# Shared expert's rows stored bare, the normalised input added beside the expert blocks, rows scattered ahead of most conversions

**Profiler page.** One profiled execution on the slowest core, in us unless ns is written; L12 is line 12 of the kernel. 1 busy time (PEld: TensorE's weight loads), 2 busy tenths in 40 slices (PEclk: granted clock), 3 DMA queues, 4 the chain that ended last, 5 costly groups with the idle time before them and its releaser, 6 DMA issues. The chain is left out here.

```text
span 3266.7 us, 38103 instructions; the slowest of 8 cores (3225.7 to 3266.7 us)
## 1 busy us (share of the span) xinstructions
PE 2429.3 (74%) x14226; PEld 1388.4 (43%) x14226; DVE 607.4 (19%) x821; ACT 841.5 (26%) x1280; POOL 779.0 (24%) x740
## 2 busy tenths in 40 slices
PE   4888788666811821499977899999579969599950
PEld 2434333233300300244644567676336636366630
DVE  2465655453000000000000000000000000000017
ACT  2266666522100200022111213222112212122212
POOL 6133333153003000000012332241124112143212
PEclk8999999888965965799988999999789989799985
DMA  9999999375997999713365312515761574711138
GB/s 173 122 119 117 119 119 124 99 259 182 114 128 176 117 119 114 123 33 110 129 206 206 130 40 72 207 53 216 146 123 34 117 148 103 147 56 27 40 120 304
DMA packets 131984, 415.90 MB, mean 127 GB/s; under 512 B 54768, under 2 KB 55264, under 8 KB 115168
## 3 DMA queue, kind: packets, MB, share of 16 engines
q0 software_dynamic: 78032, 285.78, 49.6%
q1 hardware_dynamic: 53776, 127.68, 12.0%
HBM read 1476.51 MB, written 174.59 MB: 505 GB/s over the span
## 5 line engine op out<-in xcount | busy, mean ns | idle before, releaser
L934 PE MATMUL p<-ringB,h 128*128 128x512 bf16 x2944 | 685.1, 394 | 98.3 <-DMA ringB<-wr,widl 98.2
L914 PE MATMUL p<-xT,ringA 128*128 128x256 bf16 x5888 | 674.2, 279 | 82.6 <-DMA ringA<-wr,widl 82.6
L964 ACT ACTIVATE h<-p,b1g 128x256 bf16<-128x256 f32 x736 | 350.5, 476 | 1226.1 <-PE p L914 1226.1
L914 PEld LDWEIGHTS p<-xT,ringA 128*128 128x128 bf16 x5888 | 587.7, 100 | 170.9 <-issue 87.7
L899 PE MATMUL p<-ringB,h 128*128 128x512 bf16 x1024 | 244.3, 403 | 339.1 <-DVE misc L1113 339.1
L934 PEld LDWEIGHTS p<-ringB,h 128*128 128x128 bf16 x2944 | 294.5, 101 | 462.9 <-issue 154.0
L444 ACT ACTIVATE et<-pS,cst 128x1024 bf16<-128x1024 f32 (+1 forms) x320 | 325.1, 1079 | 172.0 <-PE pS L397 137.1
L899 PEld LDWEIGHTS p<-ringB,h 128*128 128x128 bf16 x1024 | 104.4, 103 | 477.2 <-issue 371.1
L953 ACT ACTIVATE h<-p,bs_sb 128x512 bf16<-128x512 f32 x128 | 88.0, 689 | 658.6 <-PE p L876 658.6
L1107 DVE COPY xT<-pT 128x1024 bf16<-128x1024 bf16 x46 | 31.8, 691 | 1097.7 <-PE pT L863 1097.7
L876 PE MATMUL p<-xT,ringA 128*128 128x512 bf16 x1024 | 225.2, 383 | 4.7 <-ACT h L953 3.4
(11 more groups left out here) (146 smaller groups left out, 1550.3 us busy)
## 6 DMA issues: line engine op xcount, KB each, us to landing
wxe<-wr POOLq DMA_DIRECT2D x20, 4096.0 KB, 167.6
hs<-misc SPq DMA_DIRECT2D x92, 256.0 KB, 2.4
wsh<-wr POOLq DMA_DIRECT2D x4, 4096.0 KB, 171.9
xs<-zeros SPq DMA_DIRECT2D x46, 256.0 KB, 84.4
xT<-xs SPq DMA_DIRECT2D x23, 512.0 KB, 4.3
xres<-x SPq DMA_DIRECT2D x16, 512.0 KB, 6.7
x2d<-x2o SPq DMA_DIRECT2D x16, 512.0 KB, 3.7
ringA<-wsh SPq DMA_DIRECT2D x8, 1024.0 KB, 8.5
```

Source lines behind the costliest of these rows:

```text
L914: mm = pe.matmul(p1[i % 3][:, 0:BT], wslot(c)[:, (oc % 4) * 1024 + k * 128:(oc % 4) * 1024 + k * 128 + 128], xbT[b % 2][:, k * BT:(k + 1) ...
L934: mm = pe.matmul(p2[v % 4][:, :], h[:, kc * BT + t * 128: kc * BT + t * 128 + 128], wslot(c)[:, k8 * 512:(k8 + 1) * 512], start=(kc == 0), ...
L964: act.activation(out=h[:, oc * BT:(oc + 1) * BT], in_=p1[i % 3][:, 0:BT], func=AF.Silu, bias=b1g[b % 2][:, oc:oc + 1]).then_inc(h_rdy, 1)
```

**Old kernel.**

| what (core 3, the slowest of the profiled execution) | us |
|---|---|
| median of the runs | 3266.69 |
| the profiled execution: its own time / its span | 3268.22 / 3266.7 |
| spans of the eight cores | 3225.7 to 3266.7 |
| positions written (`pos_i`, last VectorE copy starts) | 861.5 |
| first unit evacuated / second / third | 892.0 / 910.6 / 1038.4 |
| DMA share of 1200 to 1350, with 116 to 118 GB/s | 0.99 to 1.01 |
| DMA share of 1400 to 1450, with 22 GB/s | 0.07 |
| PE busy in 1200 to 1350 / in 1400 to 1600 | 27.6 of 150 / 200 of 200 |
| stores of units 16 and 17 start at | 1443.7, 1450.6 |
| store of unit 24, last store of the shared expert's units start at | 1554.2, 1603.4 |
| first store of an expert block's result | 1643.9 |
| DMA share of 1800 to 2000, 2200 to 2600, 2600 to 3000, 3000 to 3130 | 0.22, 0.50, 0.50, 0.09 |
| store of a block's result to `hs`, to landing: min / median / max | 2.0 / 2.4 / 15.1 |
| PE waits for weights (`ringA`, `ringB`) from 1700 to 3130 | 70.3 and 93.1 |

**Computes.**

```python
x = _layernorm(x + attention(x))                      # layer norm after the residual
# feed-forward, tokens xf (2048 x 1024 for one core), 8 experts, 2 chosen for each token
gates = softmax(relu(xf @ Wr1 + br1) @ Wr2 + br2)
tg, ti = top_k(gates, 2); tg = softmax(tg / 2)
out = silu(xf @ Ws1 + bs1) @ Ws2 + bs2                # shared expert, hidden width 4096
for e in range(8):
    h = silu(xf @ We1[e] + be1[e]) @ We2[e] + be2[e]
    out = out + sum(tg * (ti == e)) * h
x = _layernorm(x + out)
```

**Change tried.** The unit is copied out of PSUM to `half` and stored to `acc` without its base; VectorE, not SyncE, waits for the store that used the buffer before. The rows of 128 tokens are completed later: in each of the first 16 expert blocks SyncE loads 512 KB of `x2d` and 512 KB of `acc` into two buffers `mg` in the part of `xT` that is no longer used, VectorE adds them, and SyncE stores 512 KB back to `acc`. On GpSimd one quarter of expert 3's conversion stays ahead of the scatter of the rows; three quarters move behind it.

```diff
--- before.py
+++ after.py
@@ -704,6 +704,7 @@
         xg = [xT[:, i * 2048:(i + 1) * 2048] for i in range(2)]
         xbT = [xT[:, 4096 + i * 2048:4096 + (i + 1) * 2048] for i in range(2)]
         b2g = [xT[:, 8192 + i * 2048:8192 + (i + 1) * 2048].bitcast(F32) for i in range(2)]
+        mg = [xT[:, 12288 + i * 2048:12288 + (i + 1) * 2048].bitcast(F32) for i in range(2)]
         half = [misc[:, i * 512:(i + 1) * 512] for i in range(4)]
         xrow = [half[2].bitcast(BF16), half[3].bitcast(BF16)]
 
@@ -722,7 +723,9 @@
         pos_rdy = sem("pos_rdy")
         xrow_ld = [sem("xrow_ld0"), sem("xrow_ld1")]
         xrow_sc = [sem("xrow_sc0"), sem("xrow_sc1")]
-        base_ld = [sem("base_ld0"), sem("base_ld1")]
+        mg_ld = [sem("mg_ld0"), sem("mg_ld1")]
+        mg_rdy = sem("mg_rdy")
+        mg_st = sem("mg_st")
         acc_st = [sem("acc_st0"), sem("acc_st1")]
         h_mm = sem("h_mm")
         h_rdy = sem("h_rdy")
@@ -748,11 +751,6 @@
                         sp.wait_ge(xrow_sc[tt % 2], 32 * (tt // 2))
                     sp.dma_start(out=xrow[tt % 2], in_=x2h[tt * 128:(tt + 1) * 128, :]).then_inc(xrow_ld[tt % 2], 16)
 
-                def base(u):
-                    tt, dh = u // 2, u % 2
-                    sp.dma_start(out=half[u % 2], in_=x2d[tt * 128:(tt + 1) * 128, dh * 512:(dh + 1) * 512]
-                                 ).then_inc(base_ld[u % 2], 16)
-
                 def gx(b):
                     if b >= 2:
                         sp.wait_ge(xg_mm, 2 * (b - 1))
@@ -761,8 +759,6 @@
                                  ).then_inc(xg_ld[b % 2], 16)
 
                 sp.wait_ge(pos_rdy, 1)
-                base(0)
-                base(1)
                 for tt in range(NT):
                     row(tt)
                 for u in range(32):
@@ -774,12 +770,18 @@
                         sp.wait_ge(xrow_sc[0], 32 * 8)
                         sp.wait_ge(xrow_sc[1], 32 * 8)
                         gx(0)
-                    if u + 2 < 32:
-                        sp.wait_ge(acc_st[u % 2], 16 * (u // 2 + 1))
-                        base(u + 2)
+                for i in range(2):
+                    sp.wait_ge(acc_st[i], 16 * 16)
                 for b in range(NB):
                     if b + 1 < NB:
                         gx(b + 1)
+
+                    if b < NT:
+                        rows = slice(b * 128, (b + 1) * 128)
+                        if b > 0:
+                            sp.wait_ge(mg_st, 16 * b)
+                        sp.dma_start(out=mg[0], in_=x2d[rows, :]).then_inc(mg_ld[0], 16)
+                        sp.dma_start(out=mg[1], in_=acc[rows, :]).then_inc(mg_ld[1], 16)
                     for dh in range(2):
                         for t in range(2):
                             v = 4 * b + 2 * dh + t
@@ -787,17 +789,19 @@
                             sp.wait_ge(y_ev, v + 1)
                             sp.dma_start(out=hs[r0:r0 + 128, dh * 512:(dh + 1) * 512],
                                          in_=half[v % 4]).then_inc(y_st[v % 4], 16)
+                    if b < NT:
+                        sp.wait_ge(mg_rdy, b + 1)
+                        sp.dma_start(out=acc[b * 128:(b + 1) * 128, :], in_=mg[1]).then_inc(mg_st, 16)
                 for i in range(4):
                     sp.wait_ge(y_st[i], 16 * NB)
-                for i in range(2):
-                    sp.wait_ge(acc_st[i], 16 * 16)
+                sp.wait_ge(mg_st, 16 * NT)
 
             @blk.gpsimd
             def _(pool):
 
                 for c in range(8, 16):
                     pool.wait_ge(ws_ld[c], 16)
-                cast_expert(pool, 3)
+                cast_quarter(pool, 3, 0)
                 pool.wait_ge(pos_rdy, 1)
                 for tt in range(NT):
                     pool.wait_ge(xrow_ld[tt % 2], 16 * (tt // 2 + 1))
@@ -807,6 +811,8 @@
                                 ap=pos_i[:, n * 16 + tt: n * 16 + tt + 1], axis=0),
                             in_=xrow[tt % 2], in_offset=None).then_inc(xrow_sc[tt % 2], 16)
 
+                for q in range(1, 4):
+                    cast_quarter(pool, 3, q)
                 cast_expert(pool, 4)
                 cast_expert(pool, 5)
 
@@ -1107,10 +1113,12 @@
                     dve.tensor_copy(out[:, :, t * 128:(t + 1) * 128],
                                     pT.rearrange("p (k s) -> p k s", k=8)).then_inc(xb_ev, 1)
 
+                dve.wait_ge(pos_rdy, 1)
                 for u in range(32):
-                    dve.wait_ge(base_ld[u % 2], 16 * (u // 2 + 1))
+                    if u >= 2:
+                        dve.wait_ge(acc_st[u % 2], 16 * (u // 2))
                     dve.wait_ge(s_mm, u + 1)
-                    dve.tensor_tensor(half[u % 2], p2[u % 4][:, :], half[u % 2], ALU.add).then_inc(s_ev, 1)
+                    dve.tensor_copy(half[u % 2], p2[u % 4][:, :]).then_inc(s_ev, 1)
                     if u in (27, 29):
                         turned(0, (u - 27) // 2)
                 for b in range(NB):
@@ -1129,6 +1137,10 @@
                             dve.wait_ge(y_mm, 16 * b + 8 * dh + 7 + t)
                             dve.tensor_tensor(half[v % 4], p2[v % 4][:, :],
                                               b2g[b % 2][:, dh * 512:(dh + 1) * 512], ALU.add).then_inc(y_ev, 1)
+                    if b < NT:
+                        dve.wait_ge(mg_ld[0], 16 * (b + 1))
+                        dve.wait_ge(mg_ld[1], 16 * (b + 1))
+                        dve.tensor_tensor(mg[1], mg[0], mg[1], ALU.add).then_inc(mg_rdy, 1)
 
 
     with ExitStack() as ph:
```

**Predicted.** The hardware queue beside the conversions, not TensorE, was taken to bound the shared expert between 900 and 1360 us. A gain of 165 us there, less about 20 us for merges, gave 3122 us, between 3085 and 3190.

**After the run.** Run time went down by 4.5%.

The changed kernel took 3119.39 us (median; 3118.41 to 3124.16), the kernel before 3266.69 us beside it (3265.71 to 3273.76): the ratio is 0.9546, with a 95% interval of 0.9526 to 0.9566, so about 148 us less. The forecast was 3122 us. The profiled execution has a span of 3122.6 us, on core 4; the cores span 3086.7 to 3122.6.

A forecast was written before the change was run, and what follows sets the result against it.

The forecast's parts named there:

- With the load gone each unit should cost half of 48.2, 24 us: Shared expert under the conversions: a unit's load and store take 48.2 us in order; the store alone should take 24.
- The scatter can start when the positions are there: GpSimd: scatter starts at 862, not 933.6, and ends near 922, not 1035; third unit at about 925 for 1038.
- The conversions end where they did, near 1365: Weight conversions: eleven quarters from 924 at 40 us each end near 1365, with unit 21 out, against unit 10 before.
- The last group's first layer done by 1370, the shared expert's end near 1435: Shared expert on TensorE: first layer through at about 1370, eight units need 55 us more; end near 1435 for 1602.
- little more than 190 can be had: Limit on the shared expert's gain, forecast at 165 us: block 0's weights wait for the conversions, allowing little over 190.
- The scatter's 110 us of head start: Shared expert: with the scatter moved, the third unit was to come at about 925 instead of 1038.
- Only the part beside weight switches counts, about 20 us: Expert blocks: 16 merges move 25 MB, 77 us of DMA time, of which about 20 us beside weight switches is lost.
- The strongest way to a slower kernel: Expert blocks: 1 MB merge loads starve beside weight gathers and hold VectorE, 12 us in each of 16 blocks; 3290 us; slower 0.03.
- its two halves: The shared expert's gain of 165 us and the merges' price of about 20 us in the expert blocks.

**Why the prediction was right.**

The main cause of the 148 us is the pace of the shared expert's units beside the weight conversions. In the kernel before each unit needs a 256 KB load and a 256 KB store in SyncE's queue, and while the conversions keep the DMA engines full these take 48 us together, against 6.9 us for the unit's matmuls at full clock. With the load gone a unit takes 20.9 us. That alone, with the scatter left late, brings the shared expert's end forward by 123 us; with the scatter moved too it is 196 us (medians of the cores). Merging the normalised input later costs 39 us of it in the expert blocks (1592 us with the merges, 1553 without).

- *"With the load gone each unit should cost half of 48.2, 24 us"*: right in kind, 3 us too high. The Trainium skill, "DMA: Bandwidth & Descriptors", section "Queues, rings and completion order", says that each DMA engine takes turns between its queues, a packet at a time. The trace agrees: in 360 us under the conversions the changed kernel's two queues moved 2476 and 2475 packets. An estimate from these numbers: with 16 engines a turn of both queues takes 2.33 us (16 times 360 over 2475), a store of 262,144 bytes has 144 packets (4.50 MB over 2476 is 1,817 bytes each), nine for an engine, and so takes 20.9 us, a load and a store 41.9. So the 48.2 us held some 6 us in which the hardware queue had nothing ready (1425 packets to 1655). They were halved with the rest, but two stores in flight hide them: with one store in flight the pace is 28.3 us.
- *"The scatter can start when the positions are there"*: right, 862.4 for the forecast 862; it ends at 930 (922 forecast), and the third unit comes at 930 (925).
- *The conversions end where they did, near 1365*: the weight gather that waits for all of them starts at 1368.
- *The last group's first layer done by 1370, the shared expert's end near 1435*: this term was mis-sized. (1370 and the 55 us for the last eight units make 1425; the forecast does not say what the other ten are.) The layer was done at 1342 on core 4, at 1280 on the earliest core, and the end came at 1402 in the median, 33 us earlier than forecast. With the faster pace the queue was nearly three units further, and the whole layer hid under the conversions.
- *The weights of block 0 wait for the conversions, so "little more than 190 can be had"*: the measured 196 us is at this limit, but another wait is met first. Four units on, TensorE reaches the transposes of block 0's rows, and on every core it waits there for their load, 4 to 50 us. This load stands in SyncE's queue behind the store of unit 24 and lands as the conversions end; the shared expert's end follows 30 to 31 us later on each core. On core 1:

```profile
1368.90 1.01 PE L869 MATMUL pT<-identb_s,xT 128*128 128x128 bf16 x8 [47.33 <-DMA xT<-xs]
```

- The scatter's 110 us of head start and the faster pace were forecast together, and the runs show that they have to be: moving the scatter without dropping the load gave 7 us of shared end; dropping the load without moving the scatter gave 123; both gave 196. At 48 us for a unit a head start of 100 us is two units; at 21 us it is nearly five, enough to bring the 55 us of the last group's first layer under the conversions.
- *"Only the part beside weight switches counts, about 20 us"*: the place was right, the size was not, and the forecast has no working for it. The run without the merges puts it at 39 us of the blocks (33 us of the kernel's time). TensorE's waits for weights fell from 216 to 183 us in it, and all of that in the seven blocks that wait for weights; the other nine with a merge lost nothing.
- *The strongest way to a slower kernel, merge loads that starve and hold VectorE for 12 us in each block*: it did not happen. On no core does the profile show a wait of VectorE for a merge's loads; its waits in the blocks are for TensorE (on core 4 1076 us for the transposes, 371 us for the second layer).

The errors, some 31 us on the gain and 19 to 24 us on the price, cancel. That the sum hit the time within 3 us is luck; its two halves did not.

**What to carry to other kernels.**

Beside a bulk stream that fills the DMA engines, count the transfers that each step of the loop puts into its queue, in order, and keep two in flight: here a 256 KB transfer costs 21 to 28 us there and some 2.4 us elsewhere, so moving a load to a stage with half-empty engines paid, even though every row of `acc` is read and written once more for it. Price what is moved in the blocks that wait for a transfer of their own, and not thinly: here the seven blocks that wait for weights paid nearly all of it, twice what was allowed for. Ask of two parts of a change what each is worth with the other in place: a head start is worth as many steps as fit into it. And look at what else stands in the slow queue: here block 0's rows, behind a store, held up the end once the units were fast enough. Loading them earlier was not tried, and what it would give is open, since block 0's weights wait for the conversions too.

**What the runs showed of the hardware.**

- Beside a float32 to bfloat16 conversion from HBM to HBM (117 to 121 GB/s in all, DMA share 0.99 and more) a 256 KB store from SBUF lands in 27.6 us alone; with two in flight one lands every 20.9 us, 12.5 GB/s (262,144 bytes over 20.9 us). A 256 KB store takes 2.4 us (median) in the expert blocks of the kernel before.
- While both queues have work they take turns one packet for one: 2475 to 2476 on core 4 of the changed kernel from 960 to 1320, 2489 to 2489 on core 7. In this stretch the conversions' packets held 96.5% of the DMA time and the stores' 3.7%, so most of a store's time goes to the conversions' packets between its own. What packets of another size would do was not measured.
- The conversions go at the same rate beside either traffic: the last eleven quarters take from 930 to 1368, 39.8 us each, with the stores alone; with loads and stores the last eight of the kernel before took from 1035 to about 1355, 40 us each. No run has them without either.
- TensorE's granted clock followed its gaps: the three stretches of 50 us from 1200 to 1350 in the kernel before (core 3), with 8.7 to 9.8 us of work each, have 0.57 to 0.60, near the lower of its two levels (0.5, 1.2 GHz); in the changed kernel (core 4), with 20 to 50 us of work in each 50, 1000 to 1350 goes at 0.74 to 1.00. The median of a die rises from 0.88 to 0.90. This follows the waits and is not the gain's cause, since VectorE's copies wait there for stores and not for TensorE.
